# The edge stage of a graph layer: reciprocal roots by Newton's rounds on VectorE for four chunks at a time, a ring of 16 chunks, each engine's step taken oldest chunk first, and combined weights by pairs of heads

## The chip, the cores and the metric

The kernel runs on one core of a Trainium2 chip. The metric is device microseconds of one launch. TensorE (PE) multiplies, VectorE (DVE) and ScalarE (ACT) do elementwise work and read the accumulator banks, GpSimd (POOL) does elementwise work too and issues the gathers and scatters, SyncE (SP) issues plain transfers. Each engine runs its own instruction queue in order, and semaphores tie them together.

## The reference

`x` has 50000 nodes of 256 numbers, and there are 12500 edges `src -> dst`, sorted by `dst`. The first layer adds a graph step, the second a slice attention.

```python
neigh_sum  = segment_sum(layernorm(x)[src], dst, 50000)
neigh_mean = neigh_sum / maximum(degree, 1)[:, None]
out = relu(concatenate([layernorm(x), neigh_mean], -1) @ W + b)
x   = x + out / maximum(norm(out), 1e-12)
# then, with 8 heads of 64 numbers and 64 slices:
slice_weights = softmax((x_mid @ W_slice + b_slice) / clip(temperature, 0.1, 5.0))
# tokens = fx_mid^T slice_weights, attention over the tokens, spread back, @ W_out
x   = x + ffn(layernorm(x))
```

## The kernel before

There are three stages. The **edge stage** prepares weights and writes, for every node, its part of the product with the lower half of `W` plus the bias into a DRAM tensor `nbr`: SyncE first fills all of `nbr` with the bias (98 transfers `nbr<-fill` of 512 KB, L302), and the edges then overwrite the rows of the nodes that have any. The second stage goes through the nodes in 196 pairs of tiles, the third goes through them again. The second stage begins when the edge stage has ended on every engine and its last scatter has landed.

The 12500 edges are 98 **chunks** of 128. Chunk n goes through these instructions:

- GpSimd gathers the 128 source rows into `xg` (L419); `g_idx` holds the indices, which VectorE copies there (L548). `key` gets the chunk's destinations (L549).
- VectorE takes mean and variance (`bn_stats` L554, `bn_aggr` L568), adds epsilon (`e_var`, L579). GpSimd raises `e_var` to the power -1/2 for two chunks at once (`e_rstd`, L441). VectorE normalizes into `xe` (L586).
- TensorE spreads the keys (L697), VectorE compares them to a 0/1 matrix `equal` (L560), TensorE sums rows with one destination (L688), and adds what the chunk before carries over (L690). ScalarE copies the sum to `total` (L336), VectorE inverts the count (L574), ScalarE makes `mean` (L342), TensorE transposes it (L705), ScalarE copies that to `meanT` (L349), TensorE multiplies by `W2` and adds the bias (L713, L715).
- VectorE copies `need` and `s_idx` (L593, L594); ScalarE loads from `need` how many fills must have landed, waits for them and copies the result to `product` (L359). GpSimd scatters `product` to `nbr` (L424).

The order is written out by hand: each engine runs a function `step(turn, j)` once for every step s = turn * U + j (`run_steps`, first two turns and the rest unrolled, a hardware loop between), and the work of chunk n on an operation with lag L stands in step n + L. The lags and the ring are

```python
STATS_LAG, POW_LAG, SCALE_LAG = 3, 4, 6
SPREAD_LAG, MASK_LAG, SUM_LAG, MEAN_LAG, TURN_LAG, PRODUCT_LAG, SCATTER_LAG = 4, 5, 7, 8, 9, 10, 10
LAG_A = 10
```

with U = 8 slots for `xg`, `g_idx`, `key`, `e_mv`. GpSimd acts in odd steps only, on two chunks: two gathers, a root, two scatters. Ahead of the steps TensorE transposes `W_x` (L662) and, once VectorE has centred it (`wxC`, L605), combines it with `W_slice` head by head: 8 heads, three small matmuls each (L675 to L677). VectorE does further weight work in parts between steps (`part_bias`, `part_scale`, `part_high` and so on).

Of the kernel before, what the change touches and what calls it, by code (L numbers as in the profile page):

```python
# [8 lines left out]
I32 = mybir.dt.int32  # L9
ALU = mybir.AluOpType  # L10
# [3 lines left out]
P = 128  # L14
# [65 lines left out]
def build(nc, x, src, dst, gW, gb, W_fx, b_fx, W_x, b_x, W_slice, b_slice, W_q, W_k, W_v, W_out, b_out,  # L80
          temperature, out):
    with ExitStack() as ctx:
# [54 lines left out]
        with ExitStack() as stage:  # L137
# [3 lines left out]
            wxT = sb("wxT", [HD, HEADS, D], stack=stage)  # L141
            wxC = sb("wxC", [HD, HEADS, D + 1], stack=stage)
            hot = sb("hot", [1, P], stack=stage)
            ones_f = sb("ones_f", [P, P], stack=stage)
            ws = sb("ws", [HD, SLICES], stack=stage)
            bxT = sb("bxT", [HD, HEADS], stack=stage)
            bs = sb("bs", [P, SLICES], stack=stage)
# [39 lines left out]
            selected = sem("constants_selected")  # L187
            wx_turned = sem("wx_turned")
# [28 lines left out]
            need = sb("need", [1, 8], I32, stack=stage)  # L217
            g_idx = sb("g_idx", [P, 8], I32, stack=stage)
            s_idx = sb("s_idx", [P, 8], I32, stack=stage)
            key = sb("key", [P, 8, 2], stack=stage)  # L220
            xg = sb("xg", [P, 8, D], stack=stage)
            e_bn = sb("e_bn", [P, 8, 6], stack=stage)
            e_mv = sb("e_mv", [P, 8, 2], stack=stage)
            e_var = sb("e_var", [P, 8], stack=stage)
            e_rstd = sb("e_rstd", [P, 8], stack=stage)
# [23 lines left out]
            e_eps = sem("edge_var_eps")  # L249
            e_pow = sem("edge_rstd")  # L250
# [11 lines left out]
            U = 8  # L262
# [47 lines left out]
            def _(act):  # L310
# [5 lines left out]
                act.dma_start(ws[:, :], W_slice).then_inc(small, 16)  # L316
                act.dma_start(bs[:, :], b_slice.partition_broadcast(P)).then_inc(small, 16)
                act.dma_start(tinv[:, :], temperature.rearrange("a h b c -> (a h b c)").partition_broadcast(P)).then_inc(small, 16)
                act.dma_start(bo_f[:, :], b_out.partition_broadcast(P)).then_inc(small, 16)
                act.dma_start(bxT[:, :], b_x.rearrange("(h d) -> d h", d=HD)).then_inc(small, 16)  # L320
# [4 lines left out]
                for q in range(4):  # L325
                    act.wait_ge(wx_turned, q + 1)
                    act.activation(wxT[:, 2 * q:2 * q + 2, :].rearrange("d h c -> d (h c)"), bank[q][0:HD, :],
                                   ACT.Copy).then_inc(wx_copied, 1)

                def step(turn, j):  # L330
                    n = turn * U + j - SUM_LAG
                    if inside(n, CHUNKS):
                        r, m = (j - SUM_LAG) % 4, (j - SUM_LAG) % 2
                        at_least(act, mean_ready, n - 3)
                        act.wait_ge(summed, n + 1)
                        act.activation(total[:, r, :], bank[2 + m][:, 0:D + 2], ACT.Copy).then_inc(total_ready, 1)  # L336
# [7 lines left out]
                    n = turn * U + j - TURN_LAG  # L344
                    if inside(n, CHUNKS):
                        m = (j - TURN_LAG) % 2
                        at_least(act, multiplied, n - 1)
                        act.wait_ge(mean_turned, n + 1)
                        act.activation(meanT[:, m, :], bank[4 + m][:, 0:D], ACT.Copy).then_inc(meanT_ready, 1)  # L349
                    n = turn * U + j - PRODUCT_LAG  # L350
                    if inside(n, CHUNKS):
                        r, m = (j - PRODUCT_LAG) % 8, (j - PRODUCT_LAG) % 2

                        act.wait_ge(targeted, n + 1)
                        gate(act)
# [286 lines left out]
            def _(pe):  # L642
# [17 lines left out]
                for h in range(HEADS):  # L660
# [3 lines left out]
                    if h % 2:  # L664
                        last.then_inc(wx_turned, 1)
# [753 lines left out]
```

## Time and profile before

| what | value |
|---|---|
| median of 3 runs | 2676.38 us (2675.66 to 2676.72) |
| profiled execution, its own time | 2675.1 us |
| profiled execution, its span | 2673.3 us |
| last scatter of the edge stage issued | at 328.34 us |
| first work of the second stage | at 337.66 us |
| the last fill issued | at 213.8 us |

The page of the profile has the busy time of the engines over the whole span; the edge stage is its first eighth, so its engines must be read in windows of their own. A row of the timeline gives the start, the length, the engine, the line and the tiles, then in brackets how long the engine had been idle and what released it.

### The profile page before, as it was taken

To read this page: it belongs to the slowest core of one execution; us is meant where nothing else is said; L and a number is where in the kernel's file an instruction comes from. 1 tells how busy PE (TensorE), PEld (TensorE's weight loads), DVE (VectorE), ACT (ScalarE), POOL (GpSimd) and SP (SyncE) were. 2 spreads that over 40 slices of the span, in tenths; PEclk is the share of its full clock that TensorE was granted. 3 is DMA by queue.
4 is the path that set the end of the run, shared out by engine and by line. 5 is a ranking of instruction groups with operands and counts; after the bars stand their busy time and mean duration, and the time that the engine had idled before them with its cause. 6 is when DMAs were issued, how large, how long until landed. Compare 5 with 4: busy or idle time off the path is not lost. (4 is left out here: it accounts for less than half of the span.)

```text
span 2673.3 us, 55042 instructions
## 1 busy us (share of the span) xinstructions
PE 2552.8 (95%) x14793; PEld 2191.0 (82%) x14793; DVE 2330.9 (87%) x4861; ACT 1866.0 (70%) x3638; POOL 1911.4 (72%) x1651
## 2 busy tenths in 40 slices
PE   6888769999999999999999999999999899999999
PEld 5666658888888888888888888888887688888888
DVE  5666479999999999999999999999998488888888
ACT  2444468888888888888888888888887233333332
POOL 4888659999999999999999999999999100000000
PEclk8999989999999999999999999999999899999999
DMA  7994234344343343343443443433432599999996
GB/s 252 344 354 152 73 127 158 143 157 151 140 156 152 146 157 144 146 157 144 154 155 141 151 155 143 157 149 141 157 145 96 225 366 375 374 375 375 378 372 258
DMA packets 152302, 541.14 MB, mean 202 GB/s; under 512 B 18527, under 2 KB 20011, under 8 KB 152254
## 3 DMA queue, kind: packets, MB, share of 16 engines
q1 hardware_dynamic: 141388, 515.48, 50.7%
q0 software_dynamic: 9408, 24.25, 3.0%
q10 hardware_dynamic: 1458, 0.84, 0.1%
q8 instruction: 20, 0.33, 0.1%
q14 instruction: 28, 0.23, 0.0%
HBM read 272.39 MB, written 269.57 MB: 203 GB/s over the span
## 5 line engine op out<-in xcount | busy, mean ns | idle before, releaser
L1278 PE MATMUL banks<-MLH,wTH 128*128 128x512 f32 x1568 | 550.5, 394 | 2.4 <-DVE MLH L1333 2.4
L884 POOL TENSOR_TENSOR wL<-w,wH 128x1024 fp32r<-128x1024 f32 x196 | 471.3, 2405 | 2.8 <-ACT wH L1022 2.7
L1370 ACT ACTIVATE wTH<-wTg 128x2048 fp32r<-128x2048 f32 x98 | 187.7, 1916 | 367.7 <-PE banks L1279 367.7
L1279 PE MATMUL banks<-MLH,wTL 128*128 128x256 f32 x1568 | 438.2, 279 | 0.0
L899 POOL TENSOR_TENSOR w<-e,erec 128x1024 f32<-128x1024 f32 x196 | 374.6, 1911 | 0.3 <-DVE erec L979 0.3
L1278 PEld LDWEIGHTS banks<-MLH,wTH 128*128 128x128 f32 x1568 | 294.5, 188 | 73.1 <-DVE MLH L1333 2.9
L1072 PE MATMUL banks<-CL,yTH 128*128 128x512 f32 x784 | 325.1, 415 | 4.1 <-DVE yTL L984 4.0
L1090 PE MATMUL banks<-wL,yH 128*128 128x512 f32 (+1 forms) x784 | 326.2, 416 | 2.7 <-POOL wL L884 2.7
L1092 PE MATMUL banks<-wH,yL 128*128 128x512 f32 (+1 forms) x784 | 312.0, 398 | 0.0
L1094 PE MATMUL banks<-wH,yH 128*128 128x512 f32 (+1 forms) x784 | 309.5, 395 | 0.0
L1073 PE MATMUL banks<-CH,yTL 128*128 128x512 f32 x784 | 309.1, 394 | 0.0
L1074 PE MATMUL banks<-CH,yTH 128*128 128x512 f32 x784 | 308.8, 394 | 0.0
L1279 PEld LDWEIGHTS banks<-MLH,wTL 128*128 128x128 f32 x1568 | 294.6, 188 | 0.0
L1022 ACT ACTIVATE wH<-w 128x1024 fp32r<-128x1024 f32 x196 | 208.3, 1063 | 119.4 <-POOL w L899 119.4
L1290 DVE TENSOR_TENSOR wTL<-wTg,wTH 128x2048 fp32r<-128x2048 f32 x98 | 224.6, 2292 | 51.8 <-ACT wTH L1370 51.8
L878 POOL TENSOR_TENSOR roots<-squares,minus_half 128x6 f32<-128x6 f32 x200 | 266.4, 1332 | 0.9 <-DVE z L952 0.4
L998 ACT ACTIVATE wT<-banks 128x512 f32<-128x512 f32 x392 | 230.4, 588 | 51.8 <-PE banks L1106 44.1
L868 POOL TENSOR_TENSOR yL<-y,yH 128x512 fp32r<-128x512 f32 x196 | 253.1, 1291 | 16.0 <-ACT yH L1008 0.5
L892 POOL TENSOR_TENSOR x<-unit,xs 128x512 f32<-128x512 f32 x196 | 256.8, 1310 | 1.1 <-ACT unit L1039 1.0
L1142 PE MATMUL banks<-W1L,xTH 128*128 128x256 f32 x784 | 236.5, 302 | 13.3 <-DVE xTL L966 13.3
L1106 PEld LDWEIGHTS banks<-ident,w 128*128 128x128 f32 x1568 | 195.0, 141 | 57.3 <-POOL w L899 2.5
L960 DVE TENSOR_REDUCE top<-banks 128x16 f32<-128x1024 f32 x196 | 238.0, 1214 | 1.2 <-PE banks L1074 1.2
(212 smaller groups left out, 6920.7 us busy)
## 6 DMA issues: line engine op xcount, KB each, us to landing
wT_s<-wT SPq DMA_DIRECT2D x196, 512.0 KB, 3.1
wTg<-wT_s SPq DMA_DIRECT2D x98, 1024.0 KB, 7.2
nbr<-fill SPq DMA_DIRECT2D x98, 512.0 KB
ns<-nbr SPq DMA_DIRECT2D x98, 512.0 KB, 4.9
x_s<-x SPq DMA_DIRECT2D x98, 512.0 KB, 2.7
x1g<-x_s SPq DMA_DIRECT2D x98, 512.0 KB, 8.9
xs<-in_x SPq DMA_DIRECT2D x97, 512.0 KB, 3.8
out_x<-res SPq DMA_DIRECT2D x97, 512.0 KB, 5.8
```

The source lines that it names most:

```text
L878: pool.tensor_tensor(roots[:, r4, :], squares[:, r2, :], minus_half[:, :], ALU.pow).then_inc(pow_ready, 1)
L884: pool.tensor_tensor(wL[:, r2, :], w[:, r2, :], wH[:, r2, :].bitcast(F32), ALU.subtract).then_inc(wL_ready, 1)
L892: pool.tensor_tensor(flat(x1[:, gslot, t0:t0 + 2]), unit[:, r2, :], flat(xs[:, gslot, t0:t0 + 2]), ALU.add).then_inc(x1_ready, 1)
L899: pool.tensor_tensor(heads(w[:, r2, :]), heads(e[:, r2, :]), erec[:, r2, :].unsqueeze(2).to_broadcast([P, 2 * HEADS, SLICES]), ALU.mult).t ...
L1072: pe.matmul(bank[BL + t][:, :], yTH[:, r2, at], CL[:, k, :], start=(k == 0), stop=False)
L1073: pe.matmul(bank[BL + t][:, :], yTL[:, r2, at], CH[:, k, :], start=False, stop=False)
L1074: last = pe.matmul(bank[BL + t][:, :], yTH[:, r2, at], CH[:, k, :], start=False, stop=(k == KC - 1))
L1090: pe.matmul(bank[BS + k][:, :], yH[0:rows, r4, t, at], wL[0:rows, r2, cols], start=False, stop=False)
L1092: pe.matmul(bank[BS + k][:, :], yL[0:rows, r4, t, at], wH[0:rows, r2, cols], start=False, stop=False)
L1094: last = pe.matmul(bank[BS + k][:, :], yH[0:rows, r4, t, at], wH[0:rows, r2, cols], start=False, stop=end)
L1278: pe.matmul(to[:, :], wTH[:, r, at], MLH[:, k, :], start=(k == 0), stop=False)
L1279: last = pe.matmul(to[:, D:2 * D], wTL[:, r, at], MLH[:, k, D:2 * D], start=False, stop=(k == HC - 1))
```

## The change

What it does, part by part:

- **Roots.** GpSimd's root and VectorE's `e_var` are gone. VectorE computes 1/sqrt itself for four chunks at once: `e_half` = -(var + eps)/2, a first guess from the bits of the number, and three rounds of three small instructions; the first of each round, the second and the third stand at three places in a step, one round a step.
- **Ring.** U is 16: `xg`, `g_idx`, `key`, `e_mv` have 16 slots. `g_idx`, `key`, `need`, `s_idx` are copied for four chunks by one instruction each. Semaphores of gathers are shared by two chunks. A gather waits in addition for `xe` of the chunk 16 ahead of it in its slot.
- **Lags.** Gather to scatter is 14 steps in place of 10. `bn_aggr` follows right behind `bn_stats`.
- **Order in a step.** TensorE, ScalarE, GpSimd and (but for the copies of indices) VectorE take the oldest chunk first.
- **Combined weights.** `W_x` is transposed by 128 columns; `ws2` holds `W_slice` twice on a block diagonal, so that one matmul serves two heads; the bias of all heads comes in by one matmul of 512 columns. `part_centre` moves from ahead of step 0 to behind step 2, and other parts move too.

```diff
-            STATS_LAG, POW_LAG, SCALE_LAG = 3, 4, 6
-            SPREAD_LAG, MASK_LAG, SUM_LAG, MEAN_LAG, TURN_LAG, PRODUCT_LAG, SCATTER_LAG = 4, 5, 7, 8, 9, 10, 10
-            LAG_A = 10
+            STATS_LAG, SPREAD_LAG, MASK_LAG, SCALE_LAG, SUM_LAG = 3, 8, 9, 10, 11
+            MEAN_LAG, TARGET_LAG, TURN_LAG, PRODUCT_LAG, SCATTER_LAG = 12, 12, 13, 14, 14
+            LAG_A = 14
+            ROUNDS = 3
+            ROOT_STEPS = 2 + 3 * ROUNDS
+            ROOT_GUESS = float(0x5f3759df - (1 << 22) - (1 << 30))
...
-            U = 8
+            U = 16
...
                 def step(turn, j):
                     if j % 2 == 0:
                         return
-                    n = turn * U + j
-                    if inside(n, CHUNKS):
-                        pool.wait_ge(indexed, n + 1)
-                        gate(pool)
-                        gather(j - 1)
-                        gather(j)
-                    n = turn * U + j - POW_LAG - 1
-                    if inside(n, CHUNKS):
-                        r = (j - POW_LAG - 1) % 8
-                        pool.wait_ge(e_eps, n + 2)
-                        pool.tensor_tensor(e_rstd[:, r:r + 2], e_var[:, r:r + 2], minus_half[:, 0:2],
-                                           ALU.pow).then_inc(e_pow, 1)
                     n = turn * U + j - SCATTER_LAG
                     if inside(n, CHUNKS):
                         pool.wait_ge(product_ready, n + 1)
                         gate(pool)
                         scatter(j - SCATTER_LAG - 1)
                         scatter(j - SCATTER_LAG)
+                    n = turn * U + j
+                    if inside(n, CHUNKS):
+                        at_least(pool, xe_ready, n - 15)
+                        pool.wait_ge(indexed, n + 1)
+                        gate(pool)
+                        gather(j - 1)
+                        gather(j)
...
+                def root_start(turn, j):
+                    at = quad_at(turn, j, STATS_LAG + 3)
+                    if at:
+                        four, base, last = at
+                        v.wait_ge(e_aggr, last)
                         gate(v)
+                        v.tensor_scalar(e_half[:, four], e_mv[:, four, 1], LN_EPS, -0.5, ALU.add,
+                                        ALU.mult).then_inc(newton, 1)
+                        v.wait_ge(newton, base + 1)
+                        v.tensor_scalar(e_rstd[:, four].bitcast(I32), e_half[:, four].bitcast(I32), -0.5, ROOT_GUESS,
+                                        ALU.mult, ALU.add).then_inc(newton, 1)
+
+                def root_round(turn, j, part):
+                    for i in range(ROUNDS):
+                        at = quad_at(turn, j, STATS_LAG + 4 + i)
+                        if at:
+                            four, base, last = at
+                            v.wait_ge(newton, base + 2 + 3 * i + part)
+                            if part == 0:
+                                v.tensor_tensor(e_term[:, four], e_half[:, four], e_rstd[:, four],
+                                                ALU.mult).then_inc(newton, 1)
+                            elif part == 1:
+                                v.tensor_tensor(e_term[:, four], e_term[:, four], e_rstd[:, four],
+                                                ALU.mult).then_inc(newton, 1)
+                            else:
+                                v.scalar_tensor_tensor(e_rstd[:, four], e_term[:, four], 1.5, e_rstd[:, four],
+                                                       ALU.add, ALU.mult).then_inc(newton, 1)
...
-                part_centre()
-                run_steps(v, CHUNKS, LAG_A, U, 2, edge_step, {2: part_targets, 4: part_bias, 6: part_scale,
-                                                              10: part_high, 12: part_low, 15: part_fx})
+                run_steps(v, CHUNKS, LAG_A, U, 2, edge_step, {0: part_bias, 1: part_targets, 2: part_centre,
+                                                              7: part_scale, 18: part_high, 22: part_low,
+                                                              26: part_fx})
...
+                pe.matmul(bank[5][:, :], hot[0:1, :], bs_row[0:1, :, :].rearrange("a h g -> a (h g)"), start=True, stop=False)
+                pe.wait_ge(wx_copied, 2)
                 pe.wait_ge(wx_centred, 1)
-                for h in range(HEADS):
-                    cols = slice(h * SLICES, (h + 1) * SLICES)
-                    pe.matmul(bank[4][:, cols], wxC[:, h, 0:P], ws[:, :], start=True, stop=True)
-                    pe.matmul(bank[5][:, cols], wxC[:, h, P + 1:D + 1], ws[:, :], start=True, stop=False)
-                    last = pe.matmul(bank[5][:, cols], hot[0:1, :], bs[0:1, :], start=False, stop=True)
+                two_heads = ws2[:, :, :].rearrange("p a g -> p (a g)")
+                for q in range(HC):
+                    cols = slice(q * P, (q + 1) * P)
+                    pe.matmul(bank[4][:, cols], wxC[:, q, 0:P], two_heads, start=True, stop=True)
+                    last = pe.matmul(bank[5][:, cols], wxC[:, q, P + 1:D + 1], two_heads, start=False, stop=(q == HC - 1))
                 last.then_inc(c_done, 1)
```

GpSimd's queue from the first gather on, before:

```order
L419 DMA xg<-in_x,g_idx 128x256 x6
L441 ISA
L441 TENSOR_TENSOR e_rstd<-e_var,minus_half 128x2
L419 DMA xg<-in_x,g_idx 128x256 x2
L441 TENSOR_TENSOR e_rstd<-e_var,minus_half 128x2
```

and of the change, from the same place:

```order
L429 DMA xg<-in_x,g_idx 128x256 x14
L434 DMA nbr<-product,s_idx 50176x256 x2
L429 DMA xg<-in_x,g_idx 128x256 x2
L434 DMA nbr<-product,s_idx 50176x256 x2
L429 DMA xg<-in_x,g_idx 128x256 x2
```

Fourteen gathers now stand ahead of the first thing that waits for another engine's computation, where six stood; nothing but transfers is left in the queue.

VectorE's queue, one step of the pipeline in full course (the unrolled steps behind chunk 10) before:

```order
L548 COPY g_idx<-src_i 128x1
L549 COPY key<-keys 128x2
L554 BN_STATS e_bn<-xg 128x6
L560 TENSOR_TENSOR equal<-banks,key 128x256
L568 BN_AGGR e_mv<-e_bn 128x2
L574 RECIPROCAL r_count<-total 128x1
L579 TENSOR_SCALAR e_var<-e_mv 128x1
L586 TENSOR_SCALAR xe<-xg,e_mv,e_rstd 128x256
L593 COPY need<-need_i 1x1
L594 COPY s_idx<-tgt_i 128x1
```

and of the change the fullest of four steps, the one with the copies for four chunks:

```order
L553 RECIPROCAL r_count<-total 128x1
L629 TENSOR_TENSOR e_term<-e_half,e_rstd 128x4
L562 COPY g_idx<-src_i 128x4
L563 COPY key<-keys 128x8
L571 COPY need<-need_i 1x4
L572 COPY s_idx<-tgt_i 128x4
L579 TENSOR_SCALAR xe<-xg,e_mv,e_rstd 128x256
L632 TENSOR_TENSOR e_term<-e_term,e_rstd 128x4
L587 TENSOR_TENSOR equal<-banks,key 128x256
L635 SCALAR_TENSOR_TENSOR e_rstd<-e_term,e_rstd 128x4
L595 BN_STATS e_bn<-xg 128x6
L598 BN_AGGR e_mv<-e_bn 128x2
```

The step that waits for the gather (BN_STATS) moved from the front of the step to its end; the other three steps of four lack the copies, one of them the three rounds, and that one has `e_half` and the guess at its end.

TensorE's queue, one step before:

```order
L688 MATMUL banks<-xe,equal 128x258
L690 MATMUL banks<-total,equal 128x258
L697 MATMUL banks<-ident,key 128x128
L705 MATMUL banks<-ident,mean 128x128 x2
L713 MATMUL banks<-bias_z,ones_bf 128x256
L715 MATMUL banks<-W,meanT 128x256 x2
```

and now:

```order
L728 MATMUL banks<-bias_z,ones_bf 128x256
L730 MATMUL banks<-W,meanT 128x256 x2
L739 MATMUL banks<-ident,mean 128x128 x2
L749 MATMUL banks<-xe,equal 128x258
L751 MATMUL banks<-total,equal 128x258
L758 MATMUL banks<-ident,key 128x128
```

The product and the transposition, which stood behind the sum that waits for `xe`, now stand ahead of it.

## Rows read from the trace of the kernel before

**Rows 1.** Busy time in windows: span, per engine busy (instructions), clock share, DMA share, GB/s.
```profile
36.00:40.00 4.00, 2.92 (x9) 2.25 (x9) 3.11 (x11) 0.00 (x0) 0.88 (x1) 0.50 0.79 272
250.00:300.00 50.00, 41.45 (x224) 35.00 (x225) 32.01 (x175) 24.59 (x69) 40.56 (x43) 1.00 0.26 84
```

**Rows 2.** Waits between 50 and 320 us: us in total, times, longest.
```profile
DVE xe L586 <- POOL e_rstd L441: 85.8, 46, 2.8
ACT product L359 <- DVE s_idx L594: 65.9, 32, 2.3
```

**Rows 3.** Timeline of GpSimd in full course, one pair of chunks.
```profile
256.73 1.00 POOL L424 DMA_INDIRECT nbr<-product,s_idx  x1 [0.30 <-issue]
...
259.33 0.98 POOL L419 DMA_INDIRECT xg<-in_x,g_idx  x1 [0.30 <-ACT product L359]
260.32 0.74 POOL L441 TENSOR_TENSOR e_rstd<-e_var,minus_half 128x2 f32<-128x2 f32 x1
261.25 1.05 POOL L424 DMA_INDIRECT nbr<-product,s_idx  x1 [0.19 <-issue]
262.61 1.00 POOL L424 DMA_INDIRECT nbr<-product,s_idx  x1 [0.30 <-issue]
```

**Rows 4.** Timeline of GpSimd at the start of the edge stage.
```profile
17.54 1.22 POOL L419 DMA_INDIRECT xg<-in_x,g_idx  x1 [2.98 <-DVE g_idx L523]
...
21.58 1.88 POOL L419 DMA_INDIRECT xg<-in_x,g_idx  x1 [0.30 <-issue]
...
44.73 1.02 POOL L419 DMA_INDIRECT xg<-in_x,g_idx  x1 [5.24 <-DVE g_idx L548]
...
53.73 1.04 POOL L424 DMA_INDIRECT nbr<-product,s_idx  x1 [0.20 <-issue]
55.08 1.72 POOL L424 DMA_INDIRECT nbr<-product,s_idx  x1 [0.31 <-issue]
```

**Rows 5.** Timeline of VectorE and TensorE, the combined weights.
```profile
20.33 2.31 DVE L605 TENSOR_TENSOR wxC<-wxT 64x2048 f32<-64x2048 f32 x1
...
22.79 0.66 PE L675 MATMUL banks<-ws,wxC 64*128 64x64 f32 x2 [2.43 <-DVE wxC L605]
...
35.99 1.22 PE L697 MATMUL banks<-ident,key 128*128 128x128 f32 x4
```

**Rows 6.** Landing of gathers, between 100 and 200 us, then between 230 and 310.
```profile
DMA to landing us min/median/max: 3.7/4.1/4.4
...
DMA to landing us min/median/max: 2.7/2.8/3.7
```

**Rows 7.** Timeline of VectorE: a chunk's statistics alone, then two successive steps.
```profile
24.54 0.42 DVE L554 BATCH_NORM_STATS2 e_bn<-xg 128x6 f32<-128x256 f32 x1
25.11 0.18 DVE L568 BATCH_NORM_AGGREGATE e_mv<-e_bn 128x2 f32<-128x6 f32 x1
25.32 0.15 DVE L579 TENSOR_SCALAR e_var<-e_mv 128x1 f32<-128x1 f32 x1
...
255.34 0.41 DVE L586 TENSOR_SCALAR xe<-xg,e_mv,e_rstd 128x256 f32<-128x256 f32 x1 [1.72 <-POOL e_rstd L441]
...
257.25 0.58 DVE L586 TENSOR_SCALAR xe<-xg,e_mv,e_rstd 128x256 f32<-128x256 f32 x1
```

**Rows 8.** Timeline of the drain, from the last gather to the last scatter.
```profile
306.29 0.97 POOL L419 DMA_INDIRECT xg<-in_x,g_idx  x1 [0.31 <-issue]
...
310.20 1.03 PE L715 MATMUL banks<-W,meanT 128*128 128x256 f32 x4
...
312.48 1.03 PE L715 MATMUL banks<-W,meanT 128*128 128x256 f32 x4
...
320.02 0.38 ACT L359 ACTIVATE product<-banks 128x256 f32<-128x256 f32 x1
...
321.22 0.99 POOL L424 DMA_INDIRECT nbr<-product,s_idx  x1 [1.80 <-ACT product L359]
...
328.34 0.98 POOL L424 DMA_INDIRECT nbr<-product,s_idx  x1 [0.31 <-issue]
```

More of the change, by code:

```diff
@@ L216, in build @@
             need_i = sb("need_i", [1, CHUNKS], I32, stack=stage)
[L217 to L225, printed above, removed]
+            need = sb("need", [1, 16], I32, stack=stage)
+            g_idx = sb("g_idx", [P, 16], I32, stack=stage)
+            s_idx = sb("s_idx", [P, 16], I32, stack=stage)
+            key = sb("key", [P, 16, 2], stack=stage)
+            xg = sb("xg", [P, 16, D], stack=stage)
+            e_bn = sb("e_bn", [P, 16, 6], stack=stage)
+            e_mv = sb("e_mv", [P, 16, 2], stack=stage)
+            e_half = sb("e_half", [P, 16], stack=stage)
+            e_rstd = sb("e_rstd", [P, 16], stack=stage)
+            e_term = sb("e_term", [P, 16], stack=stage)
             xe = sb("xe", [P, 4, D + 2], stack=stage)
@@ L248, in build @@
             e_aggr = sem("edge_bn_aggr")
-            e_eps = sem("edge_var_eps")
-            e_pow = sem("edge_rstd")
+            newton = sem("edge_root_steps")
             xe_ready = sem("xe_ready")
@@ L366, in _ @@
                 pool.memset(src_r[:, :], 0).then_inc(filled, 1)
+                pool.memset(ws2[:, :, :], 0.0).then_inc(ws_cleared, 1)
                 pool.memset(ident[:, :], 0.0).then_inc(consts, 1)
@@ new lines, in edge_step @@
+                    root_round(turn, j, 0)
+                    n = turn * U + j
+                    if inside(n, CHUNKS) and j % 4 == 0:
+                        size = min(4, CHUNKS - n) if isinstance(n, int) else 4
+                        if not isinstance(n, int) or n >= 16:
+                            v.wait_ge(gathered[j // 2], turn * 32)
+                            v.wait_ge(gathered[j // 2 + 1], turn * 32)
+                            gate(v)
+                            v.tensor_copy(g_idx[:, j:j + size], src_i[:, bass.ds(n, size)]).then_inc(indexed, size)
+                        v.tensor_copy(key[:, j:j + size, :], keys[:, bass.ds(n, size), :]).then_inc(keyed, size)
@@ new lines, in edge_step @@
+                    n = turn * U + j - TARGET_LAG
+                    if inside(n, CHUNKS) and (j - TARGET_LAG) % 4 == 0:
+                        r = (j - TARGET_LAG) % 16
+                        size = min(4, CHUNKS - n) if isinstance(n, int) else 4
+                        for i in range(r, r + size):
+                            at_least(v, scattered_rows[i % 8], (turn * 2 + (j - TARGET_LAG) // 8 - 1) * 16)
+                        gate(v)
+                        v.tensor_copy(need[:, r:r + size], need_i[:, bass.ds(n, size)])
+                        v.tensor_copy(s_idx[:, r:r + size], tgt_i[:, bass.ds(n, size)]).then_inc(targeted, size)
@@ L588, in edge_step @@
[L588 to L594 removed]
+                    root_start(turn, j)
```

199 lines of the change are left out of this document (96 added, 103 removed).

## The prediction

> **What bounds it now.** The change touches only the first stage, so I read the profile there. Its end is the last scatter, issued at 328.34 us and done at 329.32 [rows 8]; nothing of the second stage starts ahead of it, so what the edge stage saves is saved from the whole, as long as nothing else ends it.
>
> I looked first at busy time in windows [rows 1]. In full course GpSimd is busy 40.6 of 50 us, TensorE 41.5, VectorE 32.0, ScalarE 24.6, and the DMA engines 0.26. Two engines look alike there, so the share does not decide. The waits do [rows 2]: VectorE waits 85.8 us for the root of GpSimd, 46 times, and ScalarE 65.9 us for the index that VectorE copies behind the same `xe`. The timeline of GpSimd [rows 3] shows why: from the second scatter of one pair of chunks to that of the next, 256.73 to 262.61, it is never without work. It is five things in 5.88 us: scatters and gathers that start 1.30 us apart (1.00 busy and 0.30 that the profile calls issue, also between two transfers that wait for nothing), and the root, which with its gaps takes 259.33 + 0.98 to 261.25 = 0.94. GpSimd's queue is the bound, 98 chunks are 49 such pairs, and TensorE's step is 2.28 us a chunk (310.20 to 312.48 in [rows 8]) against 2.94 of GpSimd's.
>
> The start and the drain are the second thing. The first scatter starts at 53.73 [rows 4], although gathers began at 17.54. Of that, TensorE spent 22.79 to 35.99 on the combined weights [rows 5] at half clock (0.50 of full in the window behind it [rows 1]). The drain, from the end of the last gather (306.29 + 0.97) to the end of the last scatter, is 22.1 us.
>
> **Part by part.** The new end is: first scatter S, then 42 pair-steps of p (GpSimd's steps 15, 17, ... 97, each two scatters and two gathers), then the drain.
>
> *The pair, p.* The root leaves the queue: 0.94, and the gap of 0.30 between transfers comes back: four transfers at 1.30 = 5.20. One of them was 1.36 [rows 3] (261.25 to 262.61), so 5.20 to 5.26. No other engine's own work reaches that: TensorE 2 x 2.28 = 4.56 with the same matmuls in another order. VectorE: a step without a wait took 257.25 - 255.34 = 1.91 for ten instructions [rows 7]. Newton adds 11 small ones for four chunks, at 0.15 each like `e_var` 0.41 us a chunk; `e_var` goes (0.15) and of four copies for every chunk three quarters go (3 of about 0.14, 0.42). That is 8.75 instructions a chunk in place of 10. Against that `bn_aggr` now stands right behind `bn_stats` and waits for its end: 24.54 to 25.11, 0.15 of it idle. I take 1.95 a chunk, 3.9 a pair; the bounds are 1.8 and 2.4 (every instruction at its full length), all under 2.6.
>
> But each engine waits in order, and there is a loop. A pair gathered in GpSimd's step s+1 is read by `bn_stats` at the end of VectorE's step s+3, and the product that step s+7 scatters can't be made until VectorE has passed that wait and, two steps on, written the `xe` ahead of which TensorE won't go. So three pairs of time must hold: two scatters 2.6, one gather 1.3, landing 4.1 from its issue while the fills run and 2.8 afterwards [rows 6]; VectorE 0.65 for the first statistics, 2.3 for a step with its copies or its first guess, 0.65 to the end of `xe`; TensorE's sum, spread and product 2.5 (its step of 2.28 and the start); ScalarE 0.6; and from the end of `product` to the start of the scatter 321.22 - 320.40 = 0.82 [rows 8]. That is 15.5 with the fills and 14.2 without, against 3 x 5.2 = 15.6. Under the fills (about to 215 us) the loop has no slack at all, so a late gather costs there. I take p = 5.25 over all 42 pairs: 220.5. Bounds: 5.2, and 5.6 where the loop is 1.2 us longer than these rows.
>
> *The start, S.* The centring has half the elements in each partition (2.31 us becomes about 1.2, an estimate by length [rows 5]) but now stands behind 4 us of bias and targets: TensorE starts on the weights about 1.1 us later, at 23.9. The 24 matmuls took 13.2 us, 0.55 each; 8 of them stay behind `wxC` (the bias matmul runs ahead of it): 4.4. TensorE is free at 28.3 in place of 35.99. The first scatter followed 17.7 us behind that. The pipeline is four steps deeper, but the steps at its start are only statistics, 0.75 each, and hidden by gathers still landing; the casts that lay between are moved to steps 18 to 26. I keep 17.7: S = 46.0, bounds 44 and 50. Fourteen gathers alone end at 17.54 + 14 x 1.30 = 35.7, so GpSimd idles 10 us there and the queue is no cover.
>
> *The moved parts.* They come when the loop has no slack: about 2 us. The added memset and small transfers lie ahead of 17.54, beside the loads of the edges: nothing, up to 1 us if that cover is gone. The copies of four: the gather waits for `xe` fifteen chunks back, long done.
>
> *The drain.* It is ten PE steps long in place of seven: landing 1.8 behind the end of the last gather, VectorE 3.3 to `xe` of chunk 91, sum and spread 1.3, six steps of at most 2.28 (13.7), three with the product alone 3.9, then 0.6, 0.82 and two scatters 2.3: 27.7, less a little for the last three of the six, which have no spread: 27. Before it was 22.1.
>
> Sum: 46.0 + 220.5 + 2 + 27 = 295.5, against 329.3: 33.8 us less. Against the profiled execution's 2675.1 this is 2641.3; the median of the runs shown is 1.3 above that execution, so 2642.6.
>
> **A row and a rule.** One gather took 1.88 us in place of 1.00 beside the 2.31 us `wxC` subtraction on VectorE, and one scatter took 1.72 [rows 4, 5]: large VectorE instructions hold GpSimd up. In full course the transfers took 1.00 to 1.05 beside VectorE's small ones [rows 3]. The Trainium skill says in "SBUF — State Buffer", section "Who interferes with whom", that a VectorE instruction with two inputs in SBUF, or in a two-port mode, and a GpSimd instruction exclude each other for the whole length of one. By the row of full course Newton costs GpSimd nothing; by that rule it is the second rival below.
>
> **Rivals.**
> 1. *The loop binds.* VectorE's step is 2.3, not 1.95, or gathers land later because more of them now run beside the fills. p = 5.6, end 46 + 235 + 2 + 27 = 310: 19 us less, 2657. For it: the loop is at 15.5 of 15.6. Against: half of the stretch has 1.3 us less landing.
> 2. *Newton holds GpSimd up.* Each of its 11 instructions (0.15) delays a descriptor write: 0.82 us a pair, p = 6.0. End 46 + 252 + 2 + 27 = 327: 2 us less, no change that can be measured. Against it: the small copies and `e_var` did no such thing in [rows 3].
> 3. *Slower.* The same loop, with a gather landing much later than any in [rows 6]: the ring lets sixteen gathers run beside the fills. From p = (329.3 + 5.4 - 75)/42 = 6.18 on it is slower by 0.2%; the loop would have to be 18.5 us, 3.0 more than my sum, so a landing of 7.1 against a maximum of 4.4. At 8 us of landing all through, p = 6.5, the end is 348, the time 2695.
> 4. *More.* The chain at the start is shorter than 17.7 because the casts are out of it, S = 44, and p = 5.2, drain 25: end 287.5, 42 us less, 2634.5.
>
> **How the numbers follow.** The forecast has 0.50, rival 1 0.20, rival 2 0.06, rival 3 0.05, rival 4 0.19. The range takes in the forecast's own bounds (2637 to 2651), rival 4 and rival 1 with some of what is beyond: 2631 to 2662. Slower or faster by under 0.2% (5.4 us, about what a measurement of this kernel tells from nothing) has rival 2 and a little of the first: same 0.07; slower 0.05; faster 0.88.
>
> **What would show it.** Right: GpSimd's starts 1.30 us apart with no root between and its idle time behind `product` near zero between 60 and 260 us; VectorE waits for gathers (`bn_stats`) while the fills run and hardly any wait for `newton`; the first scatter near 46; the last near 294. Wrong: GpSimd waiting for `product` again and again in full course (rival 1), or transfers of 1.1 to 1.4 us with no idle time (rival 2). What I could have missed: that ScalarE, whose product now stands first and waits for a register load, passes its wait on to the rest of its step.

## The result and the profile after

The changed kernel took 2685.2 us, median of 11 runs (2676.8 to 2687.74), against 2674.6 for the kernel before beside it on the same chip (11 runs, 2669.48 to 2677.96). The ratio is 1.0037, with a 95% interval of 1.0029 to 1.0045: a little **slower**, where 33.8 us less were forecast. Runs of one kernel differ by 8 to 11 us here, so a ratio is worth more below than a difference of two single times.

In the profiled executions the spans are 2679.7 and 2673.3 us. The edge stage explains most of these 6.4 us: its last scatter is done at 333.65 us instead of 329.32 [rows 8], and GpSimd begins the second stage 5.3 us later (342.97 instead of 337.66). (The profiled execution of the changed kernel, 2682.1 us, is 3.1 us faster than its median; no trace shows where the others lose that.) The forecast for that scatter was 295.5, so 38 us are to be found.

First the timeline of GpSimd in the kernel after, at the start of the scatters, in full course behind the last fills, and at the end; the columns are start, length, engine, line, operation and tiles, and in brackets the idle time ahead of it with what ended it.

```profile
45.70 1.02 POOL L434 DMA_INDIRECT nbr<-product,s_idx  x1 [10.14 <-ACT product L349]
...
268.22 1.01 POOL L434 DMA_INDIRECT nbr<-product,s_idx  x1 [0.30 <-issue]
...
273.42 1.01 POOL L434 DMA_INDIRECT nbr<-product,s_idx  x1 [0.30 <-issue]
...
303.66 0.98 POOL L429 DMA_INDIRECT xg<-in_x,g_idx  x1 [0.31 <-ACT product L349]
304.95 1.01 POOL L434 DMA_INDIRECT nbr<-product,s_idx  x1 [0.30 <-issue]
...
332.66 0.99 POOL L434 DMA_INDIRECT nbr<-product,s_idx  x1 [0.30 <-issue]
342.97 0.11 POOL L883 MEMSET mv<- 128x16 f32 x1 [9.32 <-POOLq L137]
```

The first scatter starts at 45.70, where 46.0 was forecast. From 268.22 to 273.42 a pair takes 5.20 us with nothing but the gap of 0.30 between transfers: that is the forecast's p, where [rows 3] had 5.88. Both ends of the sum are there. What lies between is not: the 42 pair-steps from 45.70 to 304.95 took 259.25 us, 6.17 each, and 5.25 was forecast.

The waits of the kernel after between 50 and 320 us (us in total, times, longest) say who is waited for.

```profile
ACT mean L361 <- DVE r_count L553: 87.0, 59, 4.4
DVE e_bn L595 <- DMA xg<-in_x,g_idx: 54.5, 33, 4.7
POOL nbr L434 <- ACT product L349: 50.7, 22, 5.6
...
DVE need L571 <- issue: 11.5, 14, 3.5
```

and GpSimd's wait between 60 and 260 us alone, where the prediction wanted it near zero:

```profile
POOL nbr L434 <- ACT product L349: 38.1, 17, 5.6
```

The root is gone from the list that [rows 2] led with. In its place VectorE waits 54.5 us for gathers, ScalarE waits 87.0 us for VectorE's reciprocal, and GpSimd, which was the bound, waits 50.7 us for `product`. That last number holds the loss: 17 of its 22 waits, 38.1 us, fall between 60 and 260 us, on the engine that should have none. The row with "issue" is odd: VectorE stood still for up to 3.5 us and waited for nothing that the profile shows.

The windows (span, per engine busy and instructions, granted clock, DMA share, GB/s) place it.

```profile
100.00:140.00 40.00, 34.55 (x183) 27.68 (x183) 25.49 (x120) 20.02 (x56) 27.59 (x28) 1.00 0.91 335
145.00:150.00 5.00, 0.69 (x2) 0.29 (x2) 0.60 (x4) 1.44 (x4) 1.15 (x2) 0.59 0.88 324
150.00:155.00 5.00, 2.90 (x8) 2.43 (x9) 3.61 (x17) 0.90 (x2) 3.51 (x4) 0.50 0.78 274
...
265.00:305.00 40.00, 37.14 (x203) 30.66 (x202) 27.88 (x130) 21.98 (x62) 30.55 (x32) 1.00 0.30 94
```

Between 100 and 140 GpSimd issues 28 transfers in 40 us, between 265 and 305 it issues 32. And between 145 and 150 VectorE, the engine that the others wait for, executes four instructions in 5 us.

Laid out by pair-steps, from the starts of GpSimd's pairs of scatters: one to 50.91 (5.21); fifteen to 140.71, 5.99 each; two around 150 that took 8.81 and 10.52, two around 209 with 7.58 and 10.21, two around 258 with 7.63 and 8.88; six between the first two pairs of these at 6.10, six between the next two at 5.34; and eight to 304.95 at 5.24. Over 5.25 the six long ones are 22.1 us, the fifteen 11.1, the first six between 5.1, the rest 0.5: 38.8, of which 2 stood in the forecast as moved parts. So there are **two losses**: a pace of 6 in place of 5.2 while the fills run, and three single holes of some 7 us.

**The holes.** The timeline of the kernel after around the first (rows of VectorE, TensorE, ScalarE and GpSimd picked from it):

```profile
146.67 0.16 DVE L553 RECIPROCAL r_count<-total 128x1 f32<-128x1 f32 x1 [3.67 <-issue]
...
149.52 1.01 POOL L434 DMA_INDIRECT nbr<-product,s_idx  x1 [3.85 <-ACT product L349]
...
150.96 0.16 DVE L571 COPY need<-need_i 1x4 int32 x1 [3.50 <-issue]
...
152.10 1.20 PE L749 MATMUL banks<-xe,equal 128*128 128x258 f32 x2 [3.98 <-DVE xe L579]
...
160.04 1.01 POOL L434 DMA_INDIRECT nbr<-product,s_idx  x1 [5.62 <-ACT product L349]
```

VectorE stops twice, 3.67 and 3.50 us, ahead of instructions for which the profile shows nothing that they waited for. The reciprocal is the first instruction of the loop's body. The same two rows stand at 201.60 (3.32) and 205.36 (2.97) and at 251.87 (3.14) and 254.69 (2.03). The loop of 16 steps runs four times (turns 2 to 5), so it jumps back three times: there is one pair of stops for each jump, and the first of each pair begins within 0.1 us of a branch of VectorE in the trace (142.91, 198.19, 248.65). The fourth branch, at 296.67, leaves the loop and does not jump, and no stop follows it. TensorE idles 3.98 us through it, and comes back at a granted clock of 0.50 (the window above), its lower level of 1.2 GHz: the sum of rows takes 1.20 us in place of 0.60. 

**The pace.** The timeline of the kernel after under the fills, two pair-steps:

```profile
116.97 1.13 POOL L434 DMA_INDIRECT nbr<-product,s_idx  x1 [1.09 <-ACT product L349]
...
118.40 1.00 POOL L434 DMA_INDIRECT nbr<-product,s_idx  x1 [0.30 <-issue]
...
119.70 0.99 POOL L429 DMA_INDIRECT xg<-in_x,g_idx  x1 [0.30 <-issue]
...
121.00 0.98 POOL L429 DMA_INDIRECT xg<-in_x,g_idx  x1 [0.30 <-issue]
...
125.40 0.43 DVE L595 BATCH_NORM_STATS2 e_bn<-xg 128x6 f32<-128x256 f32 x1 [0.80 <-DMA xg<-in_x,g_idx]
...
125.98 0.18 DVE L598 BATCH_NORM_AGGREGATE e_mv<-e_bn 128x2 f32<-128x6 f32 x1 [0.15 <-DVE e_bn L595]
126.09 0.16 DVE L553 RECIPROCAL r_count<-total 128x1 f32<-128x1 f32 x1
...
126.35 0.51 ACT L361 ACTIVATE mean<-total,r_count 128x256 f32<-128x256 f32 x1 [0.87 <-DVE r_count L553]
...
126.76 0.36 ACT L368 ACTIVATE total<-banks 128x258 f32<-128x258 f32 x1
...
127.64 0.38 ACT L349 ACTIVATE product<-banks 128x256 f32<-128x256 f32 x1 [0.52 <-issue]
...
128.89 1.01 POOL L434 DMA_INDIRECT nbr<-product,s_idx  x1 [0.98 <-ACT product L349]
```

Read it as a chain. GpSimd scatters two (116.97, 118.40) and gathers two (119.70, 121.00). `bn_stats` of a pair waits for both gathers, and gets them at 125.40, 4.4 us behind the issue of the second. The reciprocal of an old chunk, which wanted nothing of these gathers, is queued behind that wait on VectorE and comes right after `bn_aggr`. ScalarE's `mean` waits for it; and the `product` that the next scatter needs is queued on ScalarE behind `mean` and `total`. TensorE's part of that `product` was ready at 126.83 (a row left out: L730 at 125.80, 1.03). Then GpSimd goes, at 128.89. The way round, 4.03 + 4.40 + 3.49 = 11.92 us, spans **two** pair-steps, so pairs can't be shorter than 5.96 on average while a gather lands in 4.4. For the kernel after the profile has no landing times of gathers; in its version with the loop written out (the first experiment below) the landing (us, least, median, most) between 60 and 200 us is:

```profile
DMA to landing us min/median/max: 3.4/4.4/6.3
```

Without the fills it was 2.8 in the kernel before [rows 6]; the same way would be 10.3 (an estimate from these rows), 5.2 a pair, no more than GpSimd's own work.

### The profile page after: what moved, and what is told of

It is laid out like the page before. It is cut to its first block and busy times, and to the rows that moved or that the text cites. A ratio compares the mean times of both kernels' runs of the same rounds, so it can differ in the third digit from the quotient of the medians.

```text
span 2679.7 us, 54512 instructions
## 1 busy us (share of the span) xinstructions
PE 2554.9 (95%) x14754; PEld 2187.6 (82%) x14755; DVE 2328.1 (87%) x4750; ACT 1868.3 (70%) x3636; POOL 1873.8 (70%) x1603
## 5 line engine op out<-in xcount | busy, mean ns | idle before, releaser
L1040 ACT ACTIVATE wT<-banks 128x512 f32<-128x512 f32 x392 | 230.3, 587 | 50.7 <-PE banks L1148 44.6
```

## The experiments

Two reasons are at stake, and the expectations call them by letter. A: VectorE stalls at each jump back of the hardware loop, because of the length of its body. B: the loop over two pair-steps just described. Their rivals are the ones of the prediction: Newton in GpSimd's way, or a VectorE that is simply too slow.

**The loop written out.** In all engines of the changed kernel:

```diff
-    with engine.Fori(peel, full) as turn:
-        for j in range(unroll):
-            step(turn, j)
+    if peel < full:
+        with engine.Fori(peel, full) as turn:
+            ...
-                run_steps(v, CHUNKS, LAG_A, U, 2, edge_step, ...
+                run_steps(v, CHUNKS, LAG_A, U, 6, edge_step, ...
```

> The changed kernel with the edge stage's steps of all engines written out in full, no hardware loop and so no jump back; nothing else differs. Theory A (the jump back of a loop body of 16 steps costs a stall on VectorE of 3.1 to 3.7 us twice, three times): the pair-steps of 7.6 to 10.5 us at 145-160, 200-215 and 250-263 become 5.2 to 6.0, the last scatter comes about 20 us earlier, near 313, and the total is 2665. Rival (the stalls are waits for data or for scatters that land late, the loop has nothing to do with it): they stay, total 2685.

Measured: 2669.11 us, ratio 0.9981 (0.997 to 0.9992). The stops are gone; the longest time that VectorE waits for nothing shown is 0.4 us. But its waits between 50 and 320 us are those of B (87.0 and 54.5 with the loop):

```profile
ACT mean L362 <- DVE r_count L554: 77.6, 66, 4.7
DVE e_bn L596 <- DMA xg<-in_x,g_idx: 75.6, 38, 4.9
```

The 30 pair-steps from 50.31 to 235.64 took 6.18 each, the 11 from there to 293.14 5.23. The last pair of scatters starts at 319.53, 11.8 us earlier than with the loop, and not the 22 by which the long pair-steps exceeded 5.25; about 20 were expected. So the loss under the fills is larger here than in the kernel with the loop, and not all of it is B. Twenty of these 30 steps run at the full granted clock (1.00) and take 5.82 on average. In the other ten, or in the 3 us ahead of them, the clock is at its lower level for a while, and they take 6.89. One such window (columns as above):

```profile
100.00:110.00 10.00, 6.22 (x23) 4.83 (x22) 5.48 (x28) 2.48 (x7) 5.79 (x7) 0.69 0.89 332
```

There VectorE had waited 4.89 us for one gather (until 103.83), and TensorE stood idle 3.78 us (until 105.33). So a late gather seems to cost twice: by B, and by a slower TensorE behind it. The difference of the two kernels therefore doesn't give what the stalls cost by themselves; it does show that they go with the jump back.

**The same in the kernel before**, as a control:

> The kernel before with its edge steps written out in full. Control: its body of 8 steps shows at its jumps at most 0.6 us of idle time on VectorE, which GpSimd's queue hides, so by theory A nothing changes: 2675, pair-steps 5.87 throughout. If writing out helps by itself (fewer register instructions), the total is below 2670.

Measured: 2674.25, ratio 0.9998 (0.9988 to 1.0007): no difference. The body of 8 steps cost nothing that shows.

**A body of 16 steps in the kernel before**, and nothing else:

```diff
+    with engine.Fori(peel // 2, full // 2) as pair:
+        for j in range(2 * unroll):
+            step(pair * 2 + j // unroll, j % unroll)
```

> The kernel before, its edge loop with 16 steps in the body in place of 8 (two turns written out one behind the other), nothing else: same order, same ring of 8. Theory A: jumps back now stall VectorE for some us each, as in the changed kernel; 5 jumps of about 5 to 7 us that GpSimd can't hide: 20 to 30 us slower, 2695 to 2705. Rival: no difference, 2675.

Measured: 2684.6, ratio 1.0041 (1.0027 to 1.0055), as slow as the whole change, though less than half as much slower as expected (20 to 30 us, over five jumps where there are four). VectorE's waits for nothing shown, between 60 and 310 us, in the kernel before and then in this one:

```profile
DVE g_idx L548 <- issue: 3.5, 9, 0.6
```

```profile
DVE g_idx L561 <- issue: 15.2, 4, 4.8
```

Nine jumps cost 0.6 us at most each, four jumps of a body twice as long 3.8 on average, with the same instructions. `g_idx` is the first instruction of that body. Away from the stalls the pairs stay at 5.87; beside them stand longer ones (8.26, 10.13, 6.33 and 6.67, 5.99), 8 us more in all, so GpSimd's queue hides half of the 15.2.

**Only VectorE written out** in the changed kernel; the other three keep loops of 16 steps.

> The changed kernel with VectorE's steps alone written out in full; TensorE, ScalarE and GpSimd keep their loops of 16 steps. Theory A in its narrow form (only VectorE's loop body, the longest in instructions, is too long to jump back in without a stall): like the version written out on all engines, 2669, no stall over 2 us at the jumps. Rival (every engine's jump back costs): stalls stay on TensorE or ScalarE, total 2675 to 2685.

Measured: 2665.14, ratio 0.9962 (0.9948 to 0.9976), the last pair at 318.93. So the stalls are VectorE's alone. From one jump to the next VectorE's records in the trace, those of waits and registers included, are 172 to 176 in the kernel before, 308 in the changed one and 344 with the body of 16 steps. ScalarE has 199 and GpSimd some 65 in the changed one, and neither stops.

What the engine does during a stall the transfers show. The DMA engines also carry instructions, on queues of their own, and for the changed kernel the view of the queues between 100 and 300 us has, beside 3 packets of q8,

```profile
q14 instruction: 21, 0.17, 0.3%
```

while the same view of the kernel before has no instruction packet at all; none starts between 92 and 301 us, and its loop ends at 299. The body of 16 steps has 20 on q14 there. The versions written out fetch as well (15 and 11) and don't stop, so it is not fetching as such. But all six stops of the changed kernel have a packet of q14 that starts 1.8 to 2.2 us ahead of their end, as in the window 199 to 200, ahead of the end of the third at 201.60:

```profile
q14 instruction: 1, 0.01, 2.1%
```

So have the four stops of the body of 16 steps (2.1 to 2.2 us), and the nine of the two kernels below that keep this loop (1.9 to 2.3). The packets don't say which engine they are for, so what is shown is this: at nineteen stops out of nineteen VectorE goes on about 2 us behind the start of one, and where nothing is fetched there is no stop. The Trainium skill, in "Runtime: NRT & Kernel Launch", section "Instruction fetch mechanics", says that instructions come in blocks of 256, that two blocks are held, and that a taken branch to a target outside them stalls until it is fetched. The trace agrees: a fetch and a stall at each jump of 308 or 344 instructions, neither with 174. At which length between these it begins, and how it depends on where a body lies in the blocks, was not tried.

**The combined weights alone**, put in the kernel before:

```diff
-                for h in range(HEADS):
...
-                    pe.matmul(bank[4][:, cols], wxC[:, h, 0:P], ws[:, :], start=True, stop=True)
...
+                for q in range(HC):
+                    cols = slice(q * P, (q + 1) * P)
+                    pe.matmul(bank[4][:, cols], wxC[:, q, 0:P], two_heads, start=True, stop=True)
```

> The kernel before with the combined weights by two heads alone (transposes by 128 columns, W_slice on a block diagonal, one matmul for the bias). TensorE is free about 9 us earlier than 35.99; the first scatter moves from 53.7 to 45-47 if the chain behind it just shifts, total 2667 to 2669. If GpSimd's and VectorE's own work at the start holds it instead, less than 3 us, 2673.

Measured: 2665.36, ratio 0.9966 (0.9955 to 0.9978). The first scatter is at 46.02 instead of 53.73, the pairs are 5.87 as before, and the last pair starts at 319.29, 7.8 us earlier than before: what is saved at the start (7.7) arrives at the end whole.

**The reciprocal ahead of the wait.** The test of B: it is moved to stand just ahead of `bn_stats` in each step, for a chunk that is one step younger.

```diff
+            COUNT_LAG = 11
...
-                    n = turn * U + j - MEAN_LAG
-                    if inside(n, CHUNKS):
...
+                    n = turn * U + j - COUNT_LAG
+                    if inside(n, CHUNKS):
+                        r, m = (j - COUNT_LAG) % 4, (j - COUNT_LAG) % 2
```

> The changed kernel with one instruction group of VectorE moved: the reciprocal of the count stands one step earlier and just ahead of bn_stats, in place of first in the next step, behind the wait of bn_stats for the gather. Theory B (the loop that binds under the fills runs gather, bn_stats, reciprocal, mean, the next product in ScalarE's queue, scatter, and closes over two pair-steps: 11.9 us): it now closes over three, pair-steps under the fills fall from 5.99 to 5.2-5.5, 10 to 17 us off, total 2668 to 2675. Rival (the loop runs over xe, as the prediction had it, and is just longer than summed): no change, 2685. The stalls at the jumps stay by both.

> The changed kernel with both of the last edits: steps written out in full, and the reciprocal of the count one step earlier, ahead of bn_stats. If a loop over two pair-steps under the fills and the jumps back are all that stood against the prediction's sum, pair-steps are now 5.2 to 5.4 from the first scatter (47.2 in the run with the reciprocal moved) to the last gather: 47 + 42 x 5.3 + 29 of drain = 299, last scatter near 297, total 2640 to 2645. If something else binds behind them, pair-steps stay at 5.6 or more and the total is above 2655.

Written out: 2652.13, ratio 0.9908 (0.9892 to 0.9925). ScalarE's wait for the reciprocal falls from 77.6 to 22.0 us, and 42 pair-steps take 5.43 each instead of 5.91: most 5.20, every second to fourth 5.6 to 6.3 under the fills. The rival, that the way over `xe` binds, would have changed nothing, so B is confirmed, though not in full: 2640 to 2645 was expected with pair-steps of 5.3. A part of the gain may also be TensorE's clock, which is now at 1.00 from 50 to 250 us, where it fell in the version without this edit. With the hardware loop kept: 2681.07, ratio 1.0021 (1.001 to 1.0032), where 2668 to 2675 was expected. Most of its pairs are at 5.2 to 5.7, but its jumps cost more than ever, as the timeline shows:

```profile
148.08 0.16 DVE L630 TENSOR_TENSOR e_term<-e_half,e_rstd 128x4 f32<-128x4 f32 x1 [3.79 <-issue]
...
151.96 0.16 DVE L566 COPY need<-need_i 1x4 int32 x1 [3.23 <-issue]
...
161.65 1.02 POOL L435 DMA_INDIRECT nbr<-product,s_idx  x1 [9.92 <-ACT product L350]
```

The stops are as long as they were, but GpSimd now idles 9.92, 9.04 and 8.14 us behind them. TensorE idles 9.74 us until `xe` at 152.40, ahead of which both stops now stand; that its order makes them dearer is read from the trace and was not tried by itself. Two more long pair-steps, 8.08 at 96.84 and 8.51 at 126.25, stand beside no stop: the granted clock is 0.83 in the windows from 95 to 105 and from 125 to 135 us.

**Small fills.** The rival to B's mechanism is that the order of instructions costs 6 us a pair whatever the gathers do. So the fills are taken away from beside the edges and the order is left as it is (loop written out): 128 of 1024 columns are filled in their time, the rest after the last scatter, so that `nbr` is not the reference's and the late fills lengthen the whole.

> The changed kernel written out in full, with the fills of nbr cut in two: beside the edges only 128 of the 1024 columns of each group are filled (64 KB a transfer in place of 512), the other seven eighths after the last scatter. The rows of nodes with edges are overwritten by that, so the time that counts is the one up to the last scatter; the total is longer by the late fills, some 130 us. Theory B (the two-pair loop binds only because a gather lands 4.4 us after its issue under the fills, in place of 2.8): pair-steps of 5.2 from the start, last pair's scatter near 45 + 42 x 5.22 + 25 = 289, and VectorE's waits for gathers fall from 75 us to under 45. Rival (the order of the queues binds whatever the landing): 5.8 to 6.0 as before, last pair near 319.

Measured: one run, 2753.78 us, which says nothing; the edge stage does. The DMA share between 100 and 200 us is 0.40 instead of 0.92. The landing of gathers between 60 and 200 us, and one row of the waits between 50 and 320:

```profile
DMA to landing us min/median/max: 2.8/3.0/3.2
```

```profile
ACT mean L365 <- DVE r_count L557: 70.4, 78, 2.2
POOL nbr L438 <- ACT product L353: 12.7, 6, 2.5
```

With the order unchanged, ScalarE still waits for the reciprocal 78 times (70.4 us), but 2.2 at most, and GpSimd waits 12.7 us in place of 45.3. Pairs run at 5.20 to 5.41 from 94 us on; 42 of them take 5.26 each, and the last one starts at 293.96, where 289 was expected. The granted clock between 100 and 200 us is 1.00, as with the early reciprocal, so here too a part of the gain may be TensorE's clock. It takes both: the queueing, and a landing of 4.4.

**Two steps more between gather and use.** All lags from `bn_stats` on grow by two, beside the early reciprocal.

```diff
-            STATS_LAG, SPREAD_LAG, MASK_LAG, SCALE_LAG, SUM_LAG = 3, 8, 9, 10, 11
-            MEAN_LAG, TARGET_LAG, TURN_LAG, PRODUCT_LAG, SCATTER_LAG = 12, 12, 13, 14, 14
-            LAG_A = 14
+            STATS_LAG, SPREAD_LAG, MASK_LAG, SCALE_LAG, SUM_LAG = 5, 10, 11, 12, 13
+            MEAN_LAG, TARGET_LAG, TURN_LAG, PRODUCT_LAG, SCATTER_LAG = 14, 14, 15, 16, 16
+            LAG_A = 16
+            COUNT_LAG = 13
```

> The version written out in full with the early reciprocal, and every lag from bn_stats on larger by 2 (statistics 5, scatter 16): a gather now has a pair-step more of GpSimd's time before anything in order waits for it. Pair-steps were 5.43 on average in that version, 5.6 to 6.3 each third or fourth under the fills. If landing and the way to the product are what is left, they become 5.21: 42 x 0.2 = 9 us off, 4.4 of it lost to a drain two steps longer, and the first scatter comes 2 to 4 us later: 2648 to 2652. If GpSimd's own queue is already the bound, it is slower by the drain alone, 2656 to 2658.

Measured, written out: **2637.94** (2637.19 to 2643.73), ratio 0.986 (0.9844 to 0.9877), faster than both kernels, and 10 us better than expected. The landing between 60 and 200 us is as slow as ever, and nobody minds:

```profile
DMA to landing us min/median/max: 4.2/4.6/4.8
```

```profile
174.39 1.01 POOL L436 DMA_INDIRECT nbr<-product,s_idx  x1 [0.30 <-issue]
...
179.61 1.01 POOL L436 DMA_INDIRECT nbr<-product,s_idx  x1 [0.30 <-issue]
```

Under the fills a pair takes 5.22 (the timeline of GpSimd, above), Newton's rounds on VectorE and all. The last pair of scatters starts at 289.24. Whether the two steps would do it alone, with the reciprocal left where it was, was not tried.

**The same with the hardware loops kept:**

> The version with the early reciprocal and all lags larger by 2, but with the hardware loops of 16 steps kept on all engines. Open: whether the stalls at the jumps, some 7 us of VectorE each, are hidden by the pair-step of slack that the lags add. If they are, pair-steps stay at 5.2 but for one of at most 7 at each jump, total 2640 to 2645; if not, three stalls of 5 to 10 us come back (14 to 16 us in one pair-step, as in the version with the early reciprocal alone): total 2655 to 2665.

Measured: 2641.7, ratio 0.9877 (0.986 to 0.9893). The stalls are still on VectorE, the longest yet, and the timeline shows what becomes of one:

```profile
130.48 0.17 DVE L557 COPY g_idx<-src_i 128x4 int32 x1 [4.64 <-issue]
...
132.16 1.01 POOL L435 DMA_INDIRECT nbr<-product,s_idx  x1 [0.30 <-issue]
...
140.33 1.01 POOL L435 DMA_INDIRECT nbr<-product,s_idx  x1 [3.28 <-ACT product L350]
```

A stop of 4.64 us on VectorE costs GpSimd one wait of 3.28; the three jumps lengthen pair-steps to 8.17, 8.01 and 5.91, 6.5 us in all, where they had cost 22.

## Why the prediction was wrong

**The step that failed** is the one on the loop: "an engine waits in order, and there is a loop ... So three pairs of time must hold". The loop that it worked out, over `xe` and TensorE, exists in the code; no run measures its 15.5 by itself. With the reciprocal out of the way the landing is 4.7 (median, 60 to 200 us), which would make it 16.1, 5.37 a pair (an estimate), near the 5.43 of that version, where TensorE waits 27.0 us for `xe`. But it was one path of several through the same wait. The path that binds leaves VectorE one instruction behind the wait, at the reciprocal, and comes back by the order of ScalarE's queue, not by data: `product` of an old chunk behind `mean` and `total` of a younger one. It closes over two pair-steps, and 11.92/2 = 5.96 under the fills is what the fifteen pairs have (5.99). The prediction was near it in what it could have missed: it feared that ScalarE's `product` would pass its wait on to the rest of the step. It is the other way round, the rest of the step holds the next `product`, and neither had a price. With the landing of 4.1 that it used and the 3.5 of VectorE and ScalarE seen here, 4.0 + 4.1 + 3.5 = 11.6 is 5.8 a pair, 0.55 more than it took, for some 30 pairs: an estimate of 17 us, about the 14.5 that rival 1 gives without this path.

**What it did not have at all** is the stall at the jump back of VectorE's loop. Its sum had no term for a longer body. In the trace of before the jump costs 0.6 at most, and nothing in it shows that a body of twice the length costs ten times that (3.8 against 3.5/9 = 0.4 on average). In the changed kernel it is 22 us of long pair-steps, a part of it TensorE's lower clock behind each stop; writing the loop out wins 12.

**The rest, by its own terms.** The sum was 46.0 + 220.5 + 2 + 27; measured are 45.70, 259.25 for the pairs with the moved parts, and 28.70 from there to the end.

*The start.* 45.70 for 46.0, but by two misses that cancel. The timeline of the kernel after at the combined weights:

```profile
22.27 1.22 DVE L646 TENSOR_TENSOR wxC<-wxT 128x1024 f32<-128x1024 f32 x1
22.43 1.88 POOL L429 DMA_INDIRECT xg<-in_x,g_idx  x1 [0.30 <-issue]
...
23.63 0.77 PE L718 MATMUL banks<-ws,wxC 128*128 128x128 f32 x2 [3.12 <-DVE wxC L646]
...
26.61 0.39 PE L719 MATMUL banks<-ws,wxC 128*128 128x128 f32 x2
```

TensorE starts on them at 23.63 (forecast 23.9) and ends at 27.0 (28.3); the first scatter follows 18.7 behind that (17.7).

*The pair.* 5.20 to 5.31 once the fills are over, and from the start in the version with more lag: "the root leaves the queue, four transfers at 1.30" was right. VectorE's cost was too: in the window from 265 to 305 above it is busy 27.88 us, 1.82 for each chunk's 2.61 (an estimate from that row), within the bounds of 1.8 and 2.4. Rival 2 (Newton in GpSimd's way) is refuted: between 160 and 300 us 89 of 93 transfers take 0.97 to 1.02 beside Newton's rounds, four 1.09 to 1.11. The rule that the prediction took there from the Trainium skill ("SBUF — State Buffer", section "Who interferes with whom") is narrower on its page: with two inputs in SBUF, VectorE contends with a GpSimd instruction that reads SBUF.

*Moved parts.* The five pair-steps beside which they stand (50.91 to 81.89) took 6.20 each, the ten behind them (to 140.71) 5.88: 1.6 us, where 2 were given.

*The drain.* 29.0 from the end of the last gather (304.64) to 333.65, where 27 was forecast. TensorE bounds it, as forecast, but the last six pairs of scatters come 4.82, 4.56, 4.58, 4.35, 4.15 and 3.96 us apart: the last steps cost nearly a full step each, and only the very last ones shrink. That term was 2 us short.

**The rivals.** The outcome is slower than rival 1 allowed and lies by rival 3's number (p = 6.18 from where it decides; 6.17 measured), but that is chance, as its mechanism is absent: the median landing in the version written out was 4.4, not 7. By themselves the combined weights gave 8 to 9 us; the root's move to VectorE would have given 28 more (42 x 0.67); the two losses and a longer drain took it all back.

## What to carry to other kernels

When each engine works through its queue in order, a wait delays everything behind it, and every such instruction can close a loop: list the ones behind a wait, follow each through the next engine's queue (not only its data) back to the resource, and divide each way round by the number of steps that it spans. "Oldest chunk first" is no protection if the oldest instruction stands behind the wait of the step before; placed ahead of it, with two steps more of lag, the same change was worth 32 us, and 36 with the loop written out. And before a loop body is made longer, measure the jump: here doubling VectorE's body from 174 recorded instructions stopped it for 3.3 to 4.8 us a jump, and writing the loop out cost nothing.

## What the hardware showed that was not expected

- The stall at a jump: with VectorE bodies of 308 and 344 recorded instructions 2.0 to 5.1 us, once or twice a jump, each ending 1.8 to 2.3 us behind the start of an instruction packet; with 174 never more than 0.6 us, and no such packet. Written out, none. Loops of 16 steps on ScalarE, GpSimd and TensorE alone did not lengthen the edge stage.
- Behind a stop of VectorE that leaves TensorE idle for 3.98 us TensorE's clock is lower: a granted clock of 0.50 from 150 to 155 us, and the multiplication by `W` takes 1.80 us at 154.59 in place of 1.03. The same stands behind a late gather, with no stall (0.69 from 100 to 110 us in the version written out).
- A large two-input instruction of VectorE lengthens a transfer that GpSimd issues beside it: 1.88 us in place of 1.0 for the gather at 22.43 above, beside the subtraction of 1.22. The timeline of the version with the reciprocal early and the loop written out has it again, in the middle of the course:

```profile
81.49 0.68 DVE L678 TENSOR_TENSOR WfxA<-WfxA,wfx_mid 127x512 f32<-127x512 f32 x1
81.52 1.53 POOL L436 DMA_INDIRECT nbr<-product,s_idx  x1 [0.30 <-issue]
```

  It adds 0.88 and 0.53 us, less than the length of the instruction (1.22 and 0.68), and Newton's small ones add 0.1 at most.
- ScalarE stands idle 0.52 us ahead of `product` at 127.64 and waits for nothing that the profile shows; the data had been ready for 0.8 us. A register load stands there in the code, so it is probably that. It lies in the loop of two pair-steps, and nothing here took it out.
